# Sender rows by register address: byte addresses made once, up to 22 loaded at a time, 43 chunks by rows for 30

**Profile.** How to read it: one execution, slowest core, us unless ns; L and a number is a source line. 1 busy time by engine, 2 the same in 40 slices (tenths; PEclk the granted TensorE clock), 3 DMA queues, 4 the chain that set the end, 5 groups by cost and what they waited for, 6 DMA issues and landing times.

```text
span 2018.5 us, 42296 instructions
## 1 busy us (share of the span) xinstructions
PE 1655.6 (82%) x10130; PEld 1232.4 (61%) x10130; DVE 1400.1 (69%) x3184; ACT 646.9 (32%) x981; POOL 1472.6 (73%) x1581
## 2 busy tenths in 40 slices
PE   4777877878788788787878878888888888889896
PEld 4666665656666566565646656666656666666665
DVE  4695565656566666676657777777777777777786
ACT  3554444444444444444341111111112121212221
POOL 5777777777777777777737777777777777777774
PEclk8787778888788888889869999898999898888897
DMA  7322333333333333323412222222222222222241
GB/s 200 102 81 82 82 81 81 83 85 81 83 81 81 82 87 81 83 81 81 116 41 57 59 59 58 59 59 58 59 59 58 59 59 59 59 59 58 58 109 43
DMA packets 106399, 151.49 MB, mean 75 GB/s; under 512 B 37372, under 2 KB 66470, under 8 KB 106046
## 3 DMA queue, kind: packets, MB, share of 16 engines
q0 software_dynamic: 49696, 101.15, 20.0%
q1 hardware_dynamic: 52784, 44.68, 7.5%
q10 hardware_dynamic: 3664, 2.87, 0.5%
HBM read 135.33 MB, written 13.21 MB: 74 GB/s over the span
## 4 chain that ended last, share of the span: by engine, by line
POOL 36%; SPq 34%; issue 20%; PE 5%; DMA 2%; DVE 2%; ACT 1%; POOLq 0%; DVEq 0%; ACTq 0%
POOL sent L555 36%; SPq L459 17%; SPq L455 14%; PE bank L980 1%; SPq L676 1%; PE bank L1036 1%; PE bank L965 0%; DMA radial_embedding<-basis 0%; PE bank L1042 0%; DMA sent<-up_table,senders 0%; DMA x_sb<-in_x 0%; PE bank L1054 0%; PE bank L1156 0%; PE bank L1070 0%; DMA basis<-near_lengths 0%
## 5 line engine op out<-in xcount | busy, mean ns | idle before, releaser
L555 POOL DMA_INDIRECT sent<-up_table,senders x767 | 725.3, 946 | 264.6 <-issue 229.1
L555 POOL DMA_INDIRECT sent<-h_table,senders x771 | 729.4, 946 | 256.9 <-issue 234.1
L980 PEld LDWEIGHTS bank<-onehot,msg 128*128 128x128 f32 x4704 | 643.2, 217 | 256.8 <-DVE msg L1409 140.2
L980 PE MATMUL bank<-onehot,msg 128*128 128x128 f32 x4704 | 723.2, 311 | 87.8 <-DVE msg L1409 83.5
L965 PE MATMUL bank<-Wf_sb,hid 128*128 128x128 f32 x1568 | 260.8, 318 | 169.4 <-DVE msg L1374 167.7
L965 PEld LDWEIGHTS bank<-Wf_sb,hid 128*128 128x128 f32 x1568 | 228.9, 224 | 195.5 <-DVE msg L1374 192.6
L1374 DVE TENSOR_TENSOR msg<-bank,sent 128x512 f32<-128x512 f32 x196 | 135.5, 691 | 298.1 <-issue 262.5
L1325 DVE TENSOR_TENSOR onehot<-relT,bank 128x512 f32<-128x512 f32 x392 | 266.0, 679 | 6.2 <-PE bank L980 6.0
L1390 DVE TENSOR_TENSOR dots<-sent,bank 128x384 f32<-128x384 f32 x196 | 108.6, 554 | 159.7 <-DMA sent<-up_table,senders 155.3
L786 ACT ACTIVATE soft<-soft 128x512 f32<-128x512 f32 x196 | 122.2, 623 | 244.2 <-DVE soft L1345 212.3
L1338 DVE TENSOR_TENSOR sums<-sums,bank 128x128 f32 (+1 forms) x392 | 135.8, 346 | 77.9 <-PE bank L980 64.9
(11 more groups left out here) (145 smaller groups left out, 1477.0 us busy)
## 6 DMA issues: line engine op xcount, KB each, us to landing
basis<-in_edge_weight SPq DMA_DIRECT2D x196, 100.0 KB
by_rows_sp<-up_table SPq DMA_DIRECT2D x1152, 0.5 KB
by_rows_sp<-h_table SPq DMA_DIRECT2D x1024, 0.5 KB
by_rows_act<-up_table ACTq DMA_DIRECT2D x1024, 0.5 KB
sent<-h_table,senders POOLq DMA_INDIRECT x771
sent<-up_table,senders POOLq DMA_INDIRECT x767
by_rows_act<-h_table ACTq DMA_DIRECT2D x640, 0.5 KB
basis<-near_lengths SPq DMA_DIRECT2D x196, 16.0 KB
```

The source lines that it names most:

```text
L555: pool.indirect_dma_start(sent[:, n % SLOTS, j, :], None, table, bass.IndirectOffsetOnAxis(pick, 0))\
L980: last = t_.matmul(ps[:, k, :], msg[:, p, j, k * P:(k + 1) * P], onehot[:, p, j, :], start=(j == 0), stop=(j == HALF_CHUNKS - 1))
```

**Timings so far.**

- median of 3 runs: 2015.2 us (2014.37 to 2017.42)
- span of the profiled execution: 2018.5 us
- PE busy: 1655.6 us, 82%
- DVE busy: 1400.1 us, 69%
- ACT busy: 646.9 us, 32%
- POOL busy: 1472.6 us, 73%
- chain that ended last: POOL 36%, SPq 34%, issue 20%, PE 5%

**Reference program.**

```python
# layer 0
h = features @ W_lin.T
ef = shifted_softplus(basis @ Wf1 + bf1) @ Wf2 + bf2
messages = h[senders] * ef
agg = segment_sum(messages, receivers, 6250)
x = layernorm(x + shifted_softplus(agg @ Wm1 + bm1) @ Wm2 + bm2)
# layer 1
xs, xv = s @ W_up0, einsum('nmc,mk->nkc', v, W_up1)
ss, vv = xs[senders], xv[senders]
# four products of filter, sender row and direction, summed by receiver
x = layernorm(x + out)
```

**Patch.** Once, at the start, VectorE multiplies the sender numbers in `src_i` by 512. The queues load up to 22 of these in one call and use each as a byte address in a flat view of the table. The spacings and the rows for each pair change: in layer 0 from 13 chunks by rows to 18, in layer 1 from 17 to 25. A wait is also added on a path that this input does not take (receivers that are not sorted closely enough).

```diff
+ROW_BYTES = 4 * P
...
-    row_halves = [Rows(0, "sp", 3, 16, 22, 12, halves),
-                  Rows(0, "act", 2, 16, 32, 8, halves),
-                  Rows(1, "sp", 3, 16, 18, 15, halves),
-                  Rows(1, "act", 2, 16, 20, 13, halves)]
+    row_halves = [Rows(0, "sp", 3, 16, 16, 16, halves),
+                  Rows(0, "act", 2, 16, 24, 11, halves),
+                  Rows(1, "sp", 3, 16, 12, 22, halves),
+                  Rows(1, "act", 2, 16, 16, 16, halves)]
...
-        for first in range(some[0], some[-1] + 1, 7):
-            now = range(first, min(first + 7, some[-1] + 1))
-            _, numbers_now = nc.values_load_multi_w_load_instructions(
-                src_i[pair:pair + 1, column + now[0]:column + now[-1] + 1],
-                engines=[engine_type], min_val=0, max_val=nodes - 1, skip_runtime_bounds_check_because="senders are nodes")
-            for i, number in zip(now, numbers_now):
-                eng.dma_start(by_rows[r.engine][i:i + 1, k % 2, :], table[bass.ds(number, 1), :])\
-                    .then_inc(d_by_rows[r][k % 2], 16)
+        flat = table.bitcast(U8).rearrange("(a n) c -> a (n c)", a=1)
+        _, places = nc.values_load_multi_w_load_instructions(
+            src_i[pair:pair + 1, column + some[0]:column + some[-1] + 1],
+            engines=[engine_type], min_val=0, max_val=(nodes - 1) * ROW_BYTES,
+            skip_runtime_bounds_check_because="senders are nodes")
+        for i, place in zip(some, places):
+            eng.dma_start(by_rows[r.engine][i:i + 1, k % 2, :].bitcast(U8),
+                          flat[:, bass.ds(place, ROW_BYTES)]).then_inc(d_by_rows[r][k % 2], 16)
...
-                        sp.wait_ge(d_rows[0], 16)
+                        sp.wait_ge(s_places, 1)
...
-                        act.wait_ge(d_rows[0], 16)
+                        act.wait_ge(s_places, 1)
...
         copy_turn(senders)
+        v.tensor_scalar(src_i[:], src_f, float(ROW_BYTES), None, ALU.mult).then_inc(s_places, 1)
```

More of the change, by code:

```diff
@@ L27 @@
 I16 = mybir.dt.int16
+U8 = mybir.dt.uint8
 ALU = mybir.AluOpType
@@ L379, in build @@
     s_blocks = sem("s_blocks")
+    s_places = sem("s_places")
     s_dve = sem("s_dve")
@@ L1564, in units_any @@
                 if u is served[0][-1]:
+                    dve.wait_ge(dense0_any["hidden"], len(served[0]))
                     for _ in late:
```

**Outcome.** Change in run time: +2.0%.

The kernel after takes 2057.2 us in the median (2052.2 to 2060.6, 4 runs); before, it was 2015.2 us (2014.4 to 2017.4, 4 runs). The ratio is 1.0204 with a 95% interval of 1.0192 to 1.0217: two per cent slower, with 13 gathers fewer on GpSimd. The profiled execution after has a span of 2057.9 us.

What follows compares the result with a forecast made beforehand. GpSimd was taken to bound both layers, 1538 gathers x 1.25 = 1923 us of the 2018.5 us span; 13 fewer save 16 us, 2015 - 16 = 1999 us. Predicted 2000 us, range 1996 to 2040 us.

Steps and rivals of the forecast that it cites:

- the sum for that pair: SyncE, one pair of halves in layer 1: 21.3 x 0.28 + 2.9 + 0.4 = 9.2 us, within 9.7 us.
- 13 gathers fewer are worth 16 us: GpSimd, both layers: 13 gathers fewer at 1.25 us save 16 us, 2015 to 1999 us, if nothing else becomes the pace.
- SyncE is nearly the pace already: SyncE, layer 1: a pair takes 10.2 us before, against 9.8 us for GpSimd's 7.8 gathers.
- a row with its load must fall from 0.67 to 0.44 us: SyncE, layer 1: 21.3 rows a pair must go into 9.7 us, each counted with its share of the load.
- A row falls to 0.28 us because multiply and move both go: SyncE's sender rows: from about 0.41 us each to about 0.28 us without multiply, move and their gaps.
- The load of 22 values takes 2.9 us in the likeliest case: SyncE, layer 1: one load of 22 values at 0.13 to 0.2 us a value, 2.9 to 4.4 us.
- The likeliest case is that it just fits, 2000 us: Whole kernel: SyncE's pair just fits GpSimd's pace, 2000 us; chance 0.66 of faster by over 0.2%.
- The rival that was named: SyncE, layer 1: 10.7 us a pair, 98 x 1.0 us lost, near 2095 us; chance 0.28 of slower by over 0.2%.
- The multiply on VectorE costs a microsecond at most: VectorE at the start: one more 98 x 1024 multiply adds about a microsecond at most.

**Why the prediction was wrong.**

The main cause of the measured outcome: SyncE became the pace of layer 1. It spent 10.67 us on a mean pair of halves in which it fetches sender rows, against 9.70 us of gathers for GpSimd, and 3.20 us of that was the load of addresses, because three of every six long loads start off a multiple of four values: 22 values took 4.81 us from there and 1.86 us from a multiple. With those loads alone cut at a multiple of four the same 43 chunks by rows took 2003.8 us (0.9934 of before, 0.9918 to 0.9951), where the change takes 2057.2 us (1.0204 of before). The step of the prediction that failed is the sum for that pair, 9.2 us for 10.67: the row was put at 0.28 us and took 0.333, and the load was put at 2.9 us and took 3.20.

- *GpSimd bounds the kernel at 1.25 us a gather; 13 gathers fewer are worth 16 us.* Right wherever SyncE keeps up. Layer 0 gained 9.0 us with 5 gathers fewer (958.6 for 967.6 us), and 5.5 and 7.3 us in two other kernels with the same layer 0, around the 5 x 1.25 = 6.3 us of the sum. With the loads cut the kernel came out 14 us below the kernel before measured beside it (2003.8 for 2017.8). Layer 1 lost 46.8 us instead of gaining 10.
- *SyncE is nearly the pace already, and a row with its load must fall from 0.67 to 0.44 us.* Right, and it was the test to make. It fell only to (10.67 - 0.37) / 21.33 = 0.48 us. SyncE was in truth past GpSimd's pace before already, 10.07 us a pair against 9.80, and only its lead of 36 us at the start of layer 1 hid that. With the spacings of before but one load for each pair in place of up to three, SyncE kept its lead and the kernel took the same time (0.9996).
- *A row falls to 0.28 us because multiply and move both go.* This term was mis-sized, and it is the larger miss. Only the multiply went; no reason was given for the move to go, and its 29 ns and its gap stayed. A row took 0.333 us in the mean, waits included (0.32 from start to start in a run of them). The terms 21.3 x 0.28 + 2.9 + 0.4 add up to 9.26 us, 1.4 us short of 10.67, and the row is 21.3 x 0.053 = 1.1 us of that.
- *The load of 22 values takes 2.9 us in the likeliest case, by one price for each value.* This is the other mis-sized term, 0.3 us of the 1.4, and the step that hid the cause. The price was 0.13 to 0.2 us a value "by the median and maximum", but those rows, 1.22 and 1.94 us, do not give it: for loads of 7 values they are 0.17 and 0.28 us a value, and 0.17 would have made 3.8 us for 22 values and 10.2 us for the pair, past GpSimd's 9.7. The mean of 3.20 us is within the 2.9 to 4.4 us that were stated, but there is no single price: in the kernel before 4 values took 0.49 us from a multiple of four and 7 took 1.2 or 1.77 us by where they started. The kernel before already showed both levels, and sorting its loads by first column would have shown the rule. Against the 1.85 us that the run with cut loads needed, 3.20 us is 1.35 us a pair too much, more than the overrun of 10.67 - 9.70 = 0.97 us. Had the move gone, the pair would have taken 21.3 x 0.28 + 3.2 + 0.4 = 9.6 us and just fitted; that is an estimate, not run.
- *The likeliest case is that it just fits, 2000 us.* This conclusion failed. The rival that was named, in which the move or the multiply stays or a long load costs more and a pair takes 10.7 us, is the case that came about, with a chance of 0.28 for a slower kernel; but its price of 98 us was too high. 14 of the 98 pairs carry no rows of SyncE, which leaves 84 x 0.97 = 81 us, and the gathers of layer 1 took 57 us more than their own 759 x 1.252 = 950 us. The other 24 us fit the lead that SyncE has at first: it started the embedding load of the ninth pair 34 us before that pair's first gather and of the 41st 4 us before, and GpSimd kept its full rate, 161 gathers in 200 us, until most of this lead was used up. In the run with the loads cut the lead stayed at 31 to 38 us. That the lead is the whole difference was not tested by a run of its own.
- *The multiply on VectorE costs a microsecond at most.* It took 0.67 us; the first gather starts at 38.4 us for 38.1.

The other suspects were ruled out. With the spacings of before and the new loads the kernel took 0.9996 of the time before (0.9986 to 1.0005), so neither the byte view nor the long load costs the kernel time while GpSimd is the pace. With SyncE's spacing in layer 1 alone put back, 38 chunks by rows, it took 0.9956 (0.9939 to 0.9972), so ScalarE's denser rows are no loss. With the address array moved by 4 bytes and nothing else, every load of 22 values took 4.8 us and the kernel 2301.3 us (one run). Not run: the move taken away, and a spacing of 24 rows for each pair, which would start every load on a multiple of four.

**What to carry to other kernels.**

Where a queue has become nearly the pace, add up its own time for each pair or tile: so many transfers, so many loads, and each load priced by its length and by where it starts. When one instruction shows two durations for the same count, sort them by address before taking a mean. Off-loading the bottleneck stops paying when the helper's time for each period passes the bottleneck's, here 10.67 against 9.70 us. A lead can hide this for a while: the kernel before was past the mark too, with 10.07 against 9.80 us, and lost nothing, because its lead of 36 us outlasted the layer.

**What the runs showed of the hardware.**

- A register load from on-chip memory has a price that hangs on the start address: with a start on a multiple of four values (16 bytes) in the array, 4 values took 0.49 us, 8 took 0.74, 16 took 1.26 and 22 took 1.86 us; off it 5 took 1.35, 7 took 1.77, 16 took 3.64 and 22 took 4.81 us, and SyncE and ScalarE differ by under 3% where both had the length in one layer. With the array moved by 4 bytes, the loads that start one value short of such a multiple became the fast ones, and the others slow. Values beyond the last full four are loaded at the dear price too: 7 took 1.2 us and 8 took 0.74 us. Behind another load the price was lower once: 16 values took 1.00 us there.
- The Trainium skill, "Runtime: NRT & Kernel Launch", section "Instruction fetch mechanics", states about 200 ns for each register even in bulk, of the register loads that the runtime adds. The loads here are the kernel's own. Off a multiple of four the traces agree, with 0.21 us for each further value; on one they do not, with 0.26 us for each further four.
- The Trainium skill, "DMA: Bandwidth & Descriptors", section "Latency and other measured facts", states a floor of about 600 ns for a tensor_load. The traces here go below it: four values in 0.49 us, one value in 0.44 us at the least.
- A 512-byte transfer with its address in a register costs SyncE 0.32 us from one to the next: 228 ns for the transfer, 29 ns for a move, and the gaps. With a row number that has to be multiplied first it was 0.41 us.
